# A fused transformer block on eight cores: back products by column blocks, later chunk loads, a later value product, and layer norm moved in the order of work

## What was changed

- The back products go by blocks of 512 output columns (all eight row tiles of one block, then the next block), and their weights are laid out and loaded in four quarters, each as soon as the quarter before it is read for the last time. The output is stored by column blocks.
- Weight chunks are loaded up to six slots after their place in the ring is free, and at least five slots ahead of their use.
- The value product stands six slots behind the last score of its pair (four before). Pairs with short rows use a quarter of the buffer `probsT`, not a half.
- At the start the first column half's slots 1 to 5 run ahead of the transposes of tile 4; four slots of the second half are run in two parts, for tiles 4 and 5 and then for 6 and 7. All eight first chunks are issued ahead of the statistics of tile 4.
- The normalisation of tiles 8 to 15 stands inside the slot two before its transposes, ahead of that slot's own pointwise work. Before, it stood behind that work.

```diff
-OWN_KV_AT = {11: 0, 13: 1}
-NORM_AFTER = {13: NT, **{16 + 2 * i: NT + 1 + i for i in range(NT - 1)}}
+OWN_KV_AT = {13: 0, 15: 1}
+NORM_IN = {14 + 2 * i: NT + i for i in range(NT)}
+PAIR_QUARTER = [0, 1, 2, 3, 0, 2, 0, 2]
+PAIR_BACK = [2, 3, 3, 4, 3, 2, 2, 2]
...
-                for tt in range(NT):
-                    for es in range(4):
+                for es in range(4):
+                    for tt in range(NT):
...
-        self.av_at = {first + n + 4: p for p, n in last_of_pair.items()}
+        self.av_at = {first + n + 6: p for p, n in last_of_pair.items()}
...
+        for n in range(k):
+            now += 18 if n in is_slot else 4
+            end_of.append(now)
+        self.load_at = {}
+        for n in range(N_CHUNK, len(self.chunk)):
+            at = self.chunk_end[n - N_CHUNK]
+            goal = min(end_of[at - 1] + 6 * 18, end_of[first_use[n] - 1] - 5 * 18)
+            while end_of[at] <= goal:
+                at += 1
+            self.load_at[n] = at
...
         def pair_T(pair):
-            return probsT[:, pair % 2 * 4096:(pair % 2 + 1) * 4096].rearrange(
-                "p (jt h q) -> p jt h q", jt=16, h=2)
+            tk = C.pair_of[pair].tk
+            quarter = PAIR_QUARTER[tk]
+            return probsT[:, quarter * 2048:(quarter + (1 if tk < 4 else 2)) * 2048].rearrange(
+                "p (jt h q) -> p jt h q", h=2, q=128)
...
-                if sub.pair >= 2:
-                    E.wait_ge(p_av, sub.pair - 1)
+                if sub.pair >= PAIR_BACK[sub.tk]:
+                    E.wait_ge(p_av, sub.pair - PAIR_BACK[sub.tk] + 1)
...
+            for es in range(3):
+                E.wait_ge(v_ring, C.freed[C.k_tile["down", 15, NT - 1, es]][1])
+                E.dma_start(out=y_cols[:, :, es * 512:(es + 1) * 512],
+                            in_=y_done[:, :, es * 512:(es + 1) * 512]).then_inc(d_out, 16)
             for tt in range(NT):
                 E.wait_ge(v_ring, C.freed[C.k_tile["down", 15, tt, 3]][1])
-                E.dma_start(out=y_d[tt * 128:(tt + 1) * 128, :],
-                            in_=y_sb[:, tt * 2048:(tt + 1) * 2048]).then_inc(d_out, 16)
+                E.dma_start(out=y_cols[:, tt, 1536:2048], in_=y_done[:, tt, 1536:2048]).then_inc(d_out, 16)
...
-                    E.wait_ge(p_ring, C.chunk_end[n - N_CHUNK])
+                    E.wait_ge(p_ring, C.load_at[n])
...
-            def load_back(n):
+            def load_back(n, i):
                 if n:
-                    kind, what = C.back[n - 1]
-                    E.wait_ge(p_ring, C.k_tile[kind, what, 7, 3] + 1)
+                    E.wait_ge(p_ring, C.k_tile[(*C.back[n - 1], 7, i)] + 1)
                 kind, what = C.back[n]
-                E.dma_start(out=wd_sb[:, :], in_=(wd_d if kind == "down" else wo_d)[what]).then_inc(d_wd, 16)
+                E.dma_start(out=wd_sb[:, i * 2048:(i + 1) * 2048],
+                            in_=(wd_d if kind == "down" else wo_d)[what][:, i * 2048:(i + 1) * 2048]).then_inc(d_wd, 16)
...
             part(0, 2, 4)
-            group(1)
-            group(2)
+            for j in range(1, 6):
+                group(j)
             transposes(4)
-            group(3)
+            group(6)
             transposes(5)
-            group(4)
-            group(5)
+            group(7)
+            part(8, 4, 6)
+            part(9, 4, 6)
             transposes(6)
-            group(6)
+            part(10, 4, 6)
+            part(11, 4, 6)
             transposes(7)
-            group(7)
-            E.wait_ge(v_xnt, NT)
-            E.wait_ge(a_xnt, NT)
-            for j in range(8, 16):
+            for j in range(8, 12):
+                part(j, 6, 8)
+            for j in range(12, 16):
                 slot(j)
...
# VectorE (ScalarE likewise, with normalise for moments and shift)
             def after_slot(j):
                 after_group(j)
-                if j in NORM_AFTER:
-                    moments(NORM_AFTER[j])
-                    shift(NORM_AFTER[j])
...
                     if j in OTH_AT:
                         xnt_out(OTH_AT[j])
+                    if j in NORM_IN:
+                        moments(NORM_IN[j])
+                        shift(NORM_IN[j])
```

More of the change, by code:

```diff
@@ L94, in __init__ @@
         self.slots = [sl for kind, what in self.phases if kind == "slots" for sl in what]
-        self.start = {}
         self.k_slot, self.k_tile = {}, {}
@@ L103, in __init__ @@
             if kind == "slots":
-                self.start[j] = len(what)
                 for sl in what:
@@ L145, in __init__ @@
         self.n_kv = len(kv_slots)
+        first_use = {}
+        for j, sl in enumerate(self.slots):
+            first_use.setdefault(self.chunk[sl[:3]], self.k_slot[j])
+        is_slot = set(self.k_slot.values())
+        end_of, now = [], 0
+        for n in range(k):
[8 more added lines that the diff above has]
+            self.load_at[n] = at
         late = [j for j, sl in enumerate(self.slots) if sl[0] != "q" and sl[1] == BIAS_IN]
@@ L289, in sync_program @@
                 if t >= 4:
-                    E.wait_ge(d_gu[t - 2], 16)
+                    E.wait_ge(d_gu[3 + (t - 4) // 2 * 2], 16)
                 E.dma_start(out=x_tile(t), in_=x_own_d[t * 128:(t + 1) * 128, :]).then_inc(d_own[t], 16)
@@ L306, in sync_program @@
             E.dma_start(out=bo_sb, in_=bo_d).then_inc(d_bo, 16)
+            y_cols = y_d.rearrange("(tt p) c -> p tt c", p=128)
+            y_done = y_sb[:, :].rearrange("p (tt c) -> p tt c", tt=NT)
+            for es in range(3):
+                E.wait_ge(v_ring, C.freed[C.k_tile["down", 15, NT - 1, es]][1])
+                E.dma_start(out=y_cols[:, :, es * 512:(es + 1) * 512],
+                            in_=y_done[:, :, es * 512:(es + 1) * 512]).then_inc(d_out, 16)
             for tt in range(NT):
                 E.wait_ge(v_ring, C.freed[C.k_tile["down", 15, tt, 3]][1])
-                E.dma_start(out=y_d[tt * 128:(tt + 1) * 128, :],
-                            in_=y_sb[:, tt * 2048:(tt + 1) * 2048]).then_inc(d_out, 16)
-            E.wait_ge(d_out, 16 * NT)
+                E.dma_start(out=y_cols[:, tt, 1536:2048], in_=y_done[:, tt, 1536:2048]).then_inc(d_out, 16)
+            E.wait_ge(d_out, 16 * (NT + 3))
         def gpsimd_program(E):
@@ L349, in gpsimd_program @@
             load_chunk(5)
-            rstd(4)
             load_chunk(6)
-            rstd(5)
             load_chunk(7)
-            rstd(6)
+            for t in range(4, 8):
+                rstd(t)
             E.dma_start(out=wkv_sb, in_=wkv_d).then_inc(d_wkv, 16)
-            rstd(7)
-            load_back(0)
-            events = [(C.chunk_end[n - N_CHUNK], 0, n) for n in range(N_CHUNK, len(C.chunk))]
+            for i in range(4):
+                load_back(0, i)
+            events = [(C.load_at[n], 0, n) for n in range(N_CHUNK, len(C.chunk))]
             for n in range(1, len(C.back)):
[L362 to L365, removed]
+                events += [(C.k_tile[(*C.back[n - 1], 7, i)] + 1, 1, (n, i)) for i in range(4)]
+            for j, t in NORM_IN.items():
+                events.append((C.k_slot[j], 2, t))
             for _, which, n in sorted(events):
@@ L369, in gpsimd_program @@
                 elif which == 1:
-                    load_back(n)
+                    load_back(*n)
                 else:
@@ L499, in back @@
                 n = C.back.index((kind, what))
-                E.wait_ge(d_wd, 16 * (n + 1))
+                E.wait_ge(d_wd, 64 * (n + 1))
                 if kind == "wo":
                     E.wait_ge(a_av, 16 * (what + 1))
[L503 to L506, removed]
+                for es in range(4):
+                    for tt in range(NT):
+                        if kind == "down" and es == 0 and tt % 4 == 0:
+                            E.wait_ge(v_ring, C.v_hact[what, 3, tt // 4])
                         out = bank_free(C.k_tile[kind, what, tt, es])
@@ L510, in back @@
                                    if kind == "down" else qa(4 * what + i, tt))
-                            mm = E.matmul(out, lhs, wd_sb[:, i * 2048 + es * 512: i * 2048 + (es + 1) * 512],
+                            mm = E.matmul(out, lhs, wd_sb[:, es * 2048 + i * 512: es * 2048 + (i + 1) * 512],
                                           start=(i == 0), stop=(i == 3))
@@ L630, in scalar_program @@
             after_group(0)
+            after_group(2)
             normalise(4)
-            after_group(2)
+            after_group(4)
+            normalise(5)
             xnt_out(4)
-            normalise(5)
+            after_group(6)
             xnt_out(5)
-            after_group(4)
             normalise(6)
@@ L639, in scalar_program @@
             normalise(7)
-            after_group(6)
             xnt_out(7)
+            after_group(8)
+            after_group(10)
             def after_slot(j):
@@ L646, in after_slot @@
                     kv_out(j)
-                if j in NORM_AFTER:
```

(32 more changed lines are left out.)

## The computation

```python
xn = _layernorm(x, axis=-1)                       # x: 4 x 2048 x 2048
# attention, 16 heads of 128, with one key head and one value head for all
q = (xn @ Wq).reshape(B, T, 16, 128)
k = xn @ Wk                                       # 2048 x 128
v = xn @ Wv
scores = einsum('bihd,bjd->bhij', q, k) / sqrt(128)   # causal mask, softmax
att = einsum('bhij,bjd->bihd', softmax(scores), v).reshape(B, T, C) @ Wo + bo
# feed-forward, hidden size 8192
ffn = einsum('bsh,dh->bsd', silu(xn @ w_gate.T) * (xn @ w_up.T), w_down)
out = x + att + ffn
```

## Where the time went without the edit

| what | us |
|---|---|
| time, median of 3 (lowest to highest) | 1985.49 (1836.94 to 2021.44) |
| the profiled execution, its own time | 1841.43 |
| span of its slowest core (core 5) | 1839.8 |
| spans of all cores | 1811.7 to 1839.8 |
| TensorE matmul busy | 1747.7 (95%) |
| VectorE busy | 1028.4 (56%) |
| ScalarE busy | 371.0 (20%) |
| GpSimd busy | 96.9 (5%) |

### Profiler output for the unedited kernel

How to read it: one execution, slowest core, us unless ns; L and a number is a source line. 1 busy time by engine, 2 the same in 40 slices (tenths; PEclk the granted TensorE clock), 3 DMA queues, 4 the chain that set the end, 5 groups by cost and what they waited for, 6 DMA issues and landing times.

```text
span 1839.8 us, 25627 instructions; the slowest of 8 cores (1811.7 to 1839.8 us)
## 1 busy us (share of the span) xinstructions
PE 1747.7 (95%) x8752; PEld 839.3 (46%) x8752; DVE 1028.4 (56%) x1864; ACT 371.0 (20%) x726; POOL 96.9 (5%) x186
## 2 busy tenths in 40 slices
PE   4599789997999999999999999999889999999998
PEld 2354454443444444444444444444444444444443
DVE  4326333574655666646676665576665745545625
ACT  3311320312223122133111313312203120000000
POOL 1010000000000000000000000000000000000000
PEclk8899889998999999999999999999999999999999
DMA  9484434649657475476546756636748473454224
GB/s 231 105 158 92 103 69 73 101 71 112 98 101 114 73 124 91 83 120 112 95 71 96 124 86 115 115 60 121 95 54 130 72 153 52 74 92 92 46 46 183
DMA packets 181372, 184.22 MB, mean 100 GB/s; under 512 B 156800, under 2 KB 156928, under 8 KB 175360
## 3 DMA queue, kind: packets, MB, share of 16 engines
q0 software_dynamic: 23760, 118.50, 38.3%
q1 hardware_dynamic: 157200, 63.99, 18.6%
q10 hardware_dynamic: 288, 0.10, 0.0%
HBM read 254.90 MB, written 8.39 MB: 143 GB/s over the span
## 4 chain that ended last, share of the span: by engine, by line
PE 90%; DVE 3%; ACT 2%; DMA 2%; issue 1%; POOL 0%; SPq 0%; DVEq 0%; ACTq 0%; POOLq 0%
PE ring L460 50%; PE ring L511 30%; PE avps L488 4%; PE score L475 3%; DMA probsT<-probs 2%; DVE ln_st L668 2%; ACT probs L561 2%; PE turn L390 1%; PE avps L390 1%; ACT probs L611 0%; DVE stats L712 0%; PE score L428 0%; PE score L421 0%; POOL ln_st L335 0%; PE ring L445 0%
## 5 line engine op out<-in xcount | busy, mean ns | idle before, releaser
L460 PE MATMUL ring<-xnT,gu_ring 128*128 128x512 bf16 x4592 | 1041.0, 383 | 0.0
L460 PEld LDWEIGHTS ring<-xnT,gu_ring 128*128 128x128 bf16 x4592 | 452.8, 99 | 530.4 <-issue 19.5
L746 DVE TENSOR_TENSOR y_sb<-y_sb,ring 128x512 f32<-128x512 f32 x640 | 436.2, 688 | 100.3 <-PE ring L511 98.8
L511 PE MATMUL ring<-wd_sb,hact 128*128 128x512 bf16 x2048 | 444.8, 379 | 0.6 <-DVE y_sb L746 0.6
L511 PEld LDWEIGHTS ring<-wd_sb,hact 128*128 128x128 bf16 x2048 | 200.2, 98 | 242.6 <-issue 1.1
L611 ACT ACTIVATE probs<-score,stats 128x1024 bf16<-128x1024 f32 (+2 forms) x192 | 171.8, 895 | 635.6 <-DVE stats L709 626.1
L709 DVE TENSOR_REDUCE stats<-score 128x1 f32<-128x1024 f32 (+3 forms) x128 | 131.1, 1024 | 123.8 <-PE score L475 117.2
L693 DVE SCALAR_TENSOR_TENSOR gated<-gated,ring 128x512 f32<-128x512 f32 x128 | 87.4, 683 | 151.4 <-ACT gated L592 151.4
L706 DVE TENSOR_TENSOR score<-score,mask_sb 128x256 f32<-128x256 f32 x128 | 55.4, 433 | 208.5 <-PE score L475 208.5
L697 DVE SCALAR_TENSOR_TENSOR hact<-gated,ring 128x512 bf16<-128x512 f32 x128 | 87.6, 684 | 141.6 <-PE ring L460 141.0
L592 ACT ACTIVATE gated<-ring 128x512 f32<-128x512 f32 x128 | 76.3, 596 | 396.6 <-PE ring L460 392.8
(11 more groups left out here) (52 smaller groups left out, 483.3 us busy)
## 6 DMA issues: line engine op xcount, KB each, us to landing
gu_ring<-wg_l POOLq DMA_DIRECT2D x64, 512.0 KB, 6.3
gu_ring<-wu_l POOLq DMA_DIRECT2D x64, 512.0 KB, 5.7
wd_sb<-wd_l POOLq DMA_DIRECT2D x16, 2048.0 KB, 13.9
y_sb<-x_own SPq DMA_DIRECT2D x8, 1024.0 KB, 12.5
probsT<-x_oth SPq DMA_DIRECT2D x8, 1024.0 KB, 7.6
gu_ring<-wq_l POOLq DMA_DIRECT2D x16, 512.0 KB, 5.8
wd_sb<-wo_l POOLq DMA_DIRECT2D x4, 2048.0 KB, 14.2
y<-y_sb SPq DMA_DIRECT2D x8, 1024.0 KB, 3.9
```

Of the source, the lines that this page charges most:

```text
L460: mm = E.matmul(out, w[:, dc * 128:(dc + 1) * 128], xnT[:, dc * 1024 + th * 512: dc * 1024 + (th + 1) * 512], start=(dc == 0), stop=(dc == ...
L511: mm = E.matmul(out, lhs, wd_sb[:, i * 2048 + es * 512: i * 2048 + (es + 1) * 512], start=(i == 0), stop=(i == 3))
L746: E.tensor_add(ysl, ysl, ring[k % N_RING]).then_inc(v_ring, 1)
```

## On the chip

New time over old: 0.9658, so faster.

The changed kernel takes 1776.5 us (median of 4; 1775.5 to 1777.1). Executions of either kernel can fall into a slower state (1985.49 and 2021.44 us of the kernel before, 2130.02 us of the changed one, with one die at a clock of 0.81), and the ranges and ratios here leave them out, so the times to compare with are 1836.94 and 1840.98 us. The ratio is 0.9658, 95% interval 0.963 to 0.9686, which is 3.4% faster.

The account below looks back on a forecast made before the run. TensorE was taken to bound the kernel, busy 1747.7 of 1839.8 us. Gains of 27 + 13 + 20 = 60 us off the profiled 1841 gave near 1780, and with clock regained at the start 1775 us, range 1752 to 1808.

Parts of the forecast that it names:

- the base: The time the gains were subtracted from: the profiled 1841 us of the kernel before.
- the key and value stage: From the first back's end, 161.9 us, to 269.1 us: 107 us for eight slot pairs, 77 without waits; 27 of 30 gained.
- the start: Up to the end of slot 11: from 106.4 us to near 93, 13 us less.
- the turned probabilities: TensorE's waits for transposed probabilities, with lower clock, in two stretches at 400 and 1300 us: 20 of 24 us gained.
- the clock regained at the start: Higher TensorE clock in the kernel's first part, taking the forecast from near 1780 to 1775 us.
- The waits for tiles 5, 6 and 7: TensorE's waits for normalised tiles before slot 11 ends: about 2, 4 and 4 us, at 6.6 us per tile.
- two more slots of lead and smaller, later loads: For transposed probabilities: two more 3.45 us slots and the load changes should cover most of a wait of at most 8.6 us.
- the column blocks of the back: Back products by blocks of output columns: said to cost nothing, as the back's bank waits are 0.6 us.
- The tail: The output stores at the kernel's end: said to stay within 2 us.
- The feared meeting of later chunks with the weight quarters: In the DMA queues, also with transposes: TensorE waits some 4 us in each of 16 steps; with no key-stage gain, near 1870 us.

## Afterwards

### Why the time was right and several of its steps were not

The prediction of 1775 us (1752 to 1808) met the 1776.5 us measured, in part by luck. Its first failed step is the base. It summed 66 us off the profiled 1841 us, and from there 65 were measured. Beside the median of 1985.49 us in the table the same 1775 us reads as a gain of 210 us, or 10.6%, while the change is worth 3.4%; the prediction gave no reason to pass over that median.

The terms were 27 us for the key and value stage, 13 for the start, 20 for the turned probabilities, and some 5 for "the clock regained at the start". Measured were 30.5, 12.2, 22.8 and nothing beside the 12.2: to the end of the first back TensorE was busy for 117.5 us before and 117.1 after. So the last term failed, and two terms that were too small made up for it.

The main cause is the key and value stage. Each tile's statistics stood behind the gate work of their slot, so they could not begin before that slot's matmuls had ended, and the 6.6 us from statistics to transposes did not fit into what was left. Put ahead of that work, they begin 1.5 to 2.2 us after the start of the transposes before them, and the stage went from 107.2 to 76.7 us: 17.9 us of idle TensorE, and 13.1 us of the same matmuls at a clock of 0.89 that became 1.00. With this order alone undone the stage took 105.0 us and the kernel 1804.3 us. The prediction had 27 us for this term and 30.5 were measured. It took a tile to be ready 9.1 us after the transposes before it, within a pair of 9.6, and took off 3 us for so little room. In the changed kernel the normalisation ended 7.9 us after them in the pair below (168.73 to 174.53 + 2.09 = 176.62 us) and 8.6 us in the pair before it, so the full 30 us were there. These are lines of its timeline (start us, us, engine and line, what ran, idle time before it), one pair from transposes to transposes:

```profile
168.73 0.61 PE L417 MATMUL turn<-id_sb,probs 128*128 128x128 bf16 x8
170.28 2.46 DVE L698 BATCH_NORM_STATS2 ln_st<-probsT 128x6 f32<-128x512 f32 x4
174.53 2.09 ACT L589 ACTIVATE probs<-probsT,ln_st 128x2048 bf16<-128x2048 f32 x1 [3.64 <-DVE ln_st L707]
178.32 0.61 PE L417 MATMUL turn<-id_sb,probs 128*128 128x128 bf16 x8
```

In the stage before, the waits were 2.2 to 2.9 us at each second slot, and the slots behind them took 4.1 to 5.2 us in place of 3.45. By the Trainium skill, "TensorE: Matmul & The Clock Gate", section "HAM oscillation — how this bites in real kernels", bursts of matmuls with longer waits between them start again at the lower clock. The trace agrees on the lower clock behind a wait, and shows it with waits of 2.2 to 2.9 us between some 11 us of work.

The start was forecast at 13 us and gave 12.2. The waits for tiles 5, 6 and 7 came to about 1.0, 3.9 and 3.9 us (forecast 2, 4 and 4), and slot 11 ended at 94.2 us (forecast 93).

The turned probabilities were forecast at 20 of 24 us, by "two more slots of lead and smaller, later loads". A turn below is the DMA transpose of one tile of probabilities. The size was near: behind the stage the slowest core gained 22.8 us, and that with a tail 3.1 us longer, so 25.9 us. Of its causes one was right in part, the smaller loads; that they came later and that the lead grew was not. With the value product put back to four slots the kernel took 1776.9 us, and with the chunks also loaded early again 1777.5. With both loads, chunks and back weights, timed as before the change it took 1786.0 us with six slots, and 1792.4 with four. So 16 us of this gain are shown to hang on loads and lead together. The other 10 hold the 4 us by which the profiled execution of before lay above the median of 1837, and what the buffers in quarters may be worth; no run parts them. What did it is the back weights in four quarters, issued some 7 us apart: all at once they held up the turns, which then piled up, and a turn that lands in 3 to 4 us by the median took up to 25 us before; with quarters no turn took more than 11.8. With the same four pieces issued together a turn took up to 24.0 us, so it is the times of the pieces that count and not their size. The two slots of lead cover part of such a turn at most: they take away the wait of the value product for the turn, but not the wait of a score product for the exponential that needs a buffer of `probs` back from a turn, 8.9 us at once with six slots and 9.6 with four. That wait, 9.1 us in the kernel before, was not in the prediction. So the column blocks of the back, which the prediction called free and no more, carry this gain, since they let a quarter of the weights be replaced while the next one is read.

By the Trainium skill, "DMA: Bandwidth & Descriptors", section "Queues, rings and completion order", a DMA engine takes its queues in turn, a packet at a time. That the turns grow from 3.8 to 24.0 us beside a burst of loads from another queue agrees with it, and so do 7 us of the kernel before in which the loads moved 1.21 MB in 150 packets and the turns 0.03 MB in 103. The order of packets itself is in no view here.

The tail was forecast to stay within 2 us and grew by 3.1, from 5.0 to 5.1 us after the last matmul to 8.1 to 8.2. Blocks of 2 MB begin to be stored 6.9 us apart, so the third was still under way when the last block came. With the first three blocks stored in halves the tail was 4.4 to 6.4 us and the kernel took 1772.3 us, in one run.

The feared meeting of later chunks with the weight quarters did not come: no wait for a chunk or a quarter stands in the waits of any core.

### What to carry to other kernels

Where one engine's list decides when a chain of small steps begins, put the chain ahead of the list's other work if that work has slack: here it cost no instruction and gave 28 to 30 us. When a short DMA is late, look at what else was issued in the 20 us before it, and cut the large load into pieces that are issued one by one as their places come free, before giving the consumer more lead: lead here took away one of two waits, and the pieces took away both. And say of a forecast which measured time is its base. After any change to the order of the output look at the time behind the last matmul.

### What the runs showed of the hardware

A wait of 2 to 3 us in every 14 cost some three quarters as much again in clock: in the key and value stage 17.9 us of idle time came with 13.1 us of slower matmuls. The same program also had turns of very different length from core to core (longest 12.4 us on core 6, 25.0 on core 1); which cores meet such a burst is not explained by these runs. Over 7 us in which a load of 2 MB came to its end the turns moved 0.03 MB, and a turn issued four us after that load had landed still took 17.6 us.
